# Second weights split in the first phase, pads stored after the dispatch, shared inner size 384: an attention and mixture-of-experts block

### What does this kernel compute?

```
# 32 x 64 tokens of 256; everything float32
x = x + tanh(g_xattn) * attention(layernorm(x), ctx, mask)      # softmax(q ctx^T / 16) ctx
h = layernorm(x)
shared = silu_and_mul(h @ shared_w1.T) @ shared_w2.T             # inner size 352
probs  = softmax(h @ gate_w.T)                                   # 16 experts
combine = probs at its 6 largest experts, 0 elsewhere
gate_up = einsum('th,eoh->teo', h, w1)                           # inner size 176
moe = einsum('te,tei,ehi->th', combine, silu_and_mul(gate_up), w2)
out = x + tanh(g_ffn) * (moe + shared)
```

### What was edited?

The raw second weights and their low part W2l get memory of their own, so the load no longer waits for the last readout and is put into two halves among the first phase's loads; the splits are spread over the last two groups and the first expert tiles. Buffers of the first phase (probs, ctx_in and others) move over parts of the ring and of y. The 16 pad stores now wait until all dispatches have landed, still ahead of the load of tile 12 in SyncE's program. The shared inner size is padded from 352 to 384, with zeros written once into W1s. TensorE's waits for the shared results and the low second weights come one tile later.

```diff
@@ -18,9 +18,9 @@
 IR = I // IC
 KA, KB = 112, 64
 Q2 = 4
-Q2_ORDER = (2, 0, 1, 3)
 SI = 352
 SC = -(-SI // P)
+SIP = SC * P
 W1C = KC * 2 * I
 ROW = D + E + 16
 IDC = D + E
@@ -39,11 +39,6 @@
 C_IDENT, C_IOTA, C_TRI, C_K128, C_ID1, C_PAD, C_END = 0, 128, 256, 384, 400, 416, 417
 PIECES = E
 NDISP = G * TOPK * 16
-
-
-def srows(c):
-
-    return min(P, SI - c * P)
 
 
 def sparse_block(nc, x, ctx_n, ctx_t, mask, gates, gate_w, w1, w1s, w2, w2s, consts, sel, out):
@@ -77,7 +72,10 @@
         tokens = allocator(over)("tokens", [P, U, ROW])
         over.close()
         rows = [sb("rows_0", [P, G, ROW])]
-        sb("tokens_rest", [P, U - G, ROW])
+
+
+        probs, probsT, ctx_in = sb("probs", [P, G, P]), sb("probsT", [P, G, P]), sb("ctx_in", [P, G, D])
+        sb("tokens_rest", [P, (U - G) * ROW - 2 * G * P - G * D])
         rows.append(sb("rows_1", [P, G, ROW]))
         token_ids = tokens[:, :, :].bitcast(u32)
         pad_rows = sb("pad_rows", [P, ROW])
@@ -90,7 +88,10 @@
         over.close()
         x2T.append(sb("x2T_1", [P, KC * GT]))
         y = sb("y", [P, G, D])
-        y_rings += [sb("y_more", [P, G, D]), y]
+        over = ExitStack()
+        y_rings += [allocator(over)("y_over_ctxT", [P, G, D]), y]
+        over.close()
+        ctxT_in = sb("ctxT_in", [P, G, KC, P])
         chosen = sb("chosen", [P, 2, G, E], f16)
         places = sb("places", [P, G, 8])
         place_ids = sb("place_ids", [P, 2, G, 8], u32)
@@ -103,13 +104,10 @@
         first = ExitStack()
         sb = allocator(first)
 
-        probs, probsT = sb("probs", [P, G, P]), sb("probsT", [P, G, P])
-        ctx_in, ctxT_in = sb("ctx_in", [P, G, D]), sb("ctxT_in", [P, G, KC, P])
         xn, xnT = sb("xn", [P, G, D]), sb("xnT", [P, G, KC, P])
         mask_words = sb("mask_words", [BT, T, P // 4], i32)
         mask_in = mask_words[:, :, :].bitcast(u8)
         bias, selector_r = sb("bias", [BT, T, P], f32r), sb("selector_r", [BT, P], f32r)
-        sb("spacer", [P, 384])
         x_in = sb("x_in", [P, 2, G, D])
         gate_w_in = sb("gate_w_in", [P, KC, E])
         any_valid, selector = sb("any_valid", [BT, T]), sb("selector", [BT, P])
@@ -126,19 +124,19 @@
         prefix = sb("prefix", [P, 2, 8 + E])
         full, used = sb("full", [P, E]), sb("used", [P, E + 1])
         tile_of = sb("tile_of", [P, 8])
-        sb("spacer_2", [P, 4900])
-        W1s = sb("W1s", [P, KC, 2 * SI])
+        sb("spacer", [P, 192])
+        W1s = sb("W1s", [P, KC, 2 * SIP])
         W2s = sb("W2s", [P, SC, D])
         hid_s = sb("hid_s", [P, SC, GT])
-        first.close()
-
-
-        later = ExitStack()
-        sb = allocator(later)
         over = ExitStack()
         raw2 = allocator(over)("raw2", [P, E, IC, D])
         over.close()
         W2l = sb("W2l", [P, E, IC, D], f32r)
+        first.close()
+
+
+        later = ExitStack()
+        sb = allocator(later)
         W2h = sb("W2h", [P, E, IC, D], f32r)
         gated, hidden = sb("gated", [P, 2, I]), sb("hidden", [P, 2, I])
         hTh, hTl = sb("hTh", [P, 2, IC, P], f32r), sb("hTl", [KA, 2, P], f32r)
@@ -308,15 +306,12 @@
                 sp.dma_start(sums[1][at:at + 2 * P, :].rearrange("(t p) d -> p t d", p=P),
                              y[:, 2 * h:2 * h + 2, :]).then_inc(shared_stored[h], 16)
 
-            def load_second():
-
-                sp.wait_ge(readout_done, NGRP)
-                for h in range(2):
-                    to, of = raw2[:, 8 * h:8 * h + 8, :, :], w2[:, 8 * h:8 * h + 8, :]
-                    for dst, src in ((to[0:IR, :, 0, :], of[:, :, 0:D]), (to[IR:KA, :, 0, :], of[0:KA - IR, :, D:2 * D]),
-                                     (to[0:KB, :, 1, :], of[KA - IR:IR, :, D:2 * D]),
-                                     (to[KB:2 * KB, :, 1, :], of[KA - IR:IR, :, D:2 * D])):
-                        sp.dma_start(dst, src).then_inc(raw2_in[h], 16)
+            def load_second(h):
+                to, of = raw2[:, 8 * h:8 * h + 8, :, :], w2[:, 8 * h:8 * h + 8, :]
+                for dst, src in ((to[0:IR, :, 0, :], of[:, :, 0:D]), (to[IR:KA, :, 0, :], of[0:KA - IR, :, D:2 * D]),
+                                 (to[0:KB, :, 1, :], of[KA - IR:IR, :, D:2 * D]),
+                                 (to[KB:2 * KB, :, 1, :], of[KA - IR:IR, :, D:2 * D])):
+                    sp.dma_start(dst, src).then_inc(raw2_in[h], 16)
 
             load_x(0)
             for dst, src in ((const[:, :], consts), (mask_words[:, :, :], mask), (selector[:, :], sel),
@@ -325,7 +320,8 @@
             load_ctxT(0)
             load_ctx(0)
             load_x(1)
-            sp.dma_start(W1s[:, :, :], w1s).then_inc(w1s_in, 16)
+            sp.dma_start(W1s[:, :, :].rearrange("p c (q n) -> p c q n", q=2)[:, :, :, 0:SI],
+                         w1s.rearrange("p c (q n) -> p c q n", q=2)).then_inc(w1s_in, 16)
             sp.dma_start(W2s[:, :, :].rearrange("p c n -> p (c n)"), w2s).then_inc(w2s_in, 16)
             for m in range(0, 2):
                 load_piece(m)
@@ -354,15 +350,14 @@
             store_shared(0, 0)
             store_shared(0, 1)
             load_ctxT(3)
-            load_piece(12)
-            load_piece(13)
+            for m in range(12, 16):
+                load_piece(m)
             load_ctx(3)
             store_x2(2)
-            load_piece(14)
-            load_piece(15)
+            load_second(0)
             store_shared(1, 0)
             store_shared(1, 1)
-            load_second()
+            load_second(1)
             store_x2(3)
             store_shared(2, 0)
             store_shared(2, 1)
@@ -387,7 +382,10 @@
                     store_pads()
 
             def store_pads():
+
+
                 sp.wait_ge(pad_at_made, 1)
+                sp.wait_ge(dispatched[1], NDISP * 2)
                 pad_regs = [sp.alloc_register(f"pad_at_{e}") for e in range(E)]
                 sp.load(pad_regs, pad_at[0:1, 0:E])
                 for e in range(E):
@@ -396,7 +394,6 @@
 
             def all_rows_placed():
 
-                sp.wait_ge(dispatched[1], NDISP * 2)
                 sp.wait_ge(pads_stored, 16 * (5 + E))
 
             slot_tiles(sp, step, lambda i: turn_values(sp, i, 0, 1, E * CAP), before_late=all_rows_placed)
@@ -502,12 +499,11 @@
                 if c == 1:
                     wait(pe, s_out_made, 2 * g)
                 wait(pe, s_act_made, 3 * g + c - 1)
-                r = srows(c)
-                for dst, at in [((gate_ps[c % 2], 0), (up_ps[c % 2], SI))[q] for q in parts]:
+                for dst, at in [((gate_ps[c % 2], 0), (up_ps[c % 2], SIP))[q] for q in parts]:
                     for k in range(KC):
-                        a = slice(at + c * P, at + c * P + r)
+                        a = slice(at + c * P, at + (c + 1) * P)
                         tok = slice(k * GT, (k + 1) * GT)
-                        end = nc.tensor.matmul(dst[0:r, :], W1s[:, k, a], x2T[g % 2][:, tok],
+                        end = nc.tensor.matmul(dst, W1s[:, k, a], x2T[g % 2][:, tok],
                                                start=k == 0, stop=k == KC - 1)
                 if 1 in parts:
                     end.then_inc(s_up_done, 1)
@@ -525,8 +521,8 @@
                 if h == 0 and c == SC - 1:
                     pieces += [(1, c1) for c1 in range(SC)]
                 for t, c1 in pieces:
-                    r, tok = srows(c1), slice((2 * h + t) * P, (2 * h + t + 1) * P)
-                    end = nc.tensor.matmul(outs_ps[h][:, t, :], hid_s[0:r, c1, tok], W2s[0:r, c1, :],
+                    tok = slice((2 * h + t) * P, (2 * h + t + 1) * P)
+                    end = nc.tensor.matmul(outs_ps[h][:, t, :], hid_s[:, c1, tok], W2s[:, c1, :],
                                            start=c1 == 0, stop=c1 == SC - 1)
                 if c == SC - 1:
                     end.then_inc(s_down_done, 1)
@@ -602,8 +598,8 @@
                     transpose_rows(0, 0, 0)
                 if not static or j + 1 < ST:
                     transpose_rows(j + 1, (k + 1) % U, i + (k + 1) // U)
-                if static and j == 0:
-                    pe.wait_ge(s_out_made, 2 * NGRP)
+                if static and j == 1:
+                    pe.wait_ge(s_out_made, 2 * NGRP - 1)
                 if not static or j < ST:
                     e = experts[k]
                     pe.wait_ge(c_xTl_made, j + 1)
@@ -615,8 +611,9 @@
                                             W1l[:, bass.ds(e, 1), c, :].rearrange("p e n -> p (e n)"),
                                             c == 0, c == KC - 1)
                     end.then_inc(c_up_done, 1)
-                if static and j == 1:
+                if static and j == 2:
                     pe.wait_ge(low2_made, E // Q2)
+                    pe.wait_ge(s_out_made, 2 * NGRP)
                 if (not static) or 1 <= j <= ST:
                     k1 = (k - 1) % 2
                     pe.wait_ge(c_hidden_made, j)
@@ -693,8 +690,7 @@
 
             def shared_tanh(g, c):
```

(48 more changed lines are left out.)

### What did one profiled run look like?

The page is one execution under the profiler, slowest core; times in us unless marked ns, Lnnn a source line. Parts: engine busy times, 40 slices in busy tenths (PEclk is TensorE's granted clock), DMA queues, the critical chain, the costliest instruction groups (busy, mean ns, idle before and its releaser), DMA issues.

```text
span 436.7 us, 8992 instructions
## 1 busy us (share of the span) xinstructions
PE 357.4 (82%) x2147; PEld 310.3 (71%) x2148; DVE 307.9 (70%) x1002; ACT 196.5 (45%) x561; POOL 276.7 (63%) x211
## 2 busy tenths in 40 slices
PE   0879879979979759789899898989989898998100
PEld 0656466566574449789899898989989898997100
DVE  4765895785767957758688686877878687786044
ACT  1422516226213635546465565655656565565000
POOL 0000677777777887787788676776867677676400
PEclk9986988979969889989999999999999999999555
DMA  8579567774499588488898787786878878775598
GB/s 231 183 246 339 215 201 273 248 259 158 141 264 295 200 280 302 97 150 145 142 151 152 127 141 130 126 139 111 145 119 137 142 115 141 116 114 59 103 397 316
DMA packets 59913, 80.24 MB, mean 184 GB/s; under 512 B 6770, under 2 KB 51956, under 8 KB 59894
## 3 DMA queue, kind: packets, MB, share of 16 engines
q0 software_dynamic: 20592, 28.72, 38.1%
q1 hardware_dynamic: 39302, 51.30, 38.0%
HBM read 40.00 MB, written 39.99 MB: 183 GB/s over the span
## 4 chain that ended last, share of the span: by engine, by line
PE 64%; DMA 10%; SPq 8%; DVE 7%; issue 5%; POOL 2%; ACT 2%; POOLq 0%; DVEq 0%
PE bank L422 8%; PE bank L424 7%; PE bank L423 7%; PE bank L510 5%; PE bank L597 5%; DMA sum_x<-x_in 4%; SPq L319 3%; DMA part<-sum_z 3%; PE bank L637 3%; PE bank L640 3%; PE bank L641 3%; PE bank L638 3%; PE bank L639 3%; PE bank L624 3%; PE bank L625 2%
## 5 line engine op out<-in xcount | busy, mean ns | idle before, releaser
L1132 POOL DMA_INDIRECT slots<-rows,place_ids x96 | 105.4, 1098 | 74.1 <-issue 73.2
L422 PE MATMUL bank<-W1h,xTh 128*128 x222 | 82.1, 370 | 5.0 <-DVE xTl L1083 5.0
L424 PE MATMUL bank<-W1h,xTl 128*128 x222 | 72.5, 327 | 0.0
L423 PE MATMUL bank<-W1l,xTh 128*128 x222 | 72.3, 326 | 0.0
L780 ACT ACTIVATE gated<-bank 128x176 f32<-128x176 f32 x111 | 35.3, 318 | 67.2 <-PE bank L424 67.2
L1083 DVE TENSOR_TENSOR xTl<-bank,xTh 128x256 fp32r<-128x256 f32 x111 | 47.1, 425 | 16.9 <-ACT xTh L771 13.8
L1094 DVE SCALAR_TENSOR_TENSOR gated<-gated,bank 128x176 f32<-128x176 f32 x111 | 37.5, 338 | 26.6 <-ACT gated L780 26.3
L1097 DVE SCALAR_TENSOR_TENSOR hidden<-gated,tokens,bank 128x176 f32<-128x176 f32 x111 | 44.1, 397 | 16.1 <-DVE gated L1094 0.3
L597 PE MATMUL bank<-const,tokens 128*128 128x128 f32 x222 | 43.1, 276 | 14.2 <-issue 10.6
L771 ACT CAST xTh<-bank 128x256 fp32r<-128x256 f32 x111 | 41.8, 378 | 14.7 <-PE bank L597 14.5
L422 PEld LDWEIGHTS bank<-W1h,xTh 128*128 128x128 f32 x222 | 42.5, 191 | 6.7 <-issue 5.3
(11 more groups left out here) (157 smaller groups left out, 825.6 us busy)
## 6 DMA issues: line engine op xcount, KB each, us to landing
tokens<-slots SPq DMA_DIRECT2D x111, 144.0 KB, 2.5
raw<-in_w SPq DMA_DIRECT2D x16, 352.0 KB, 5.6
slots<-pad_rows SPq DMA_DIRECT2D x17, 144.0 KB
x_in<-in_x SPq DMA_DIRECT2D x4, 512.0 KB, 6.1
ctxT_in<-in_ctx_t SPq DMA_DIRECT2D x4, 512.0 KB, 5.1
ctx_in<-in_ctx_n SPq DMA_DIRECT2D x4, 512.0 KB, 3.9
sum_x<-x_in SPq DMA_DIRECT2D x4, 512.0 KB, 4.1
sum_z<-pad_rows SPq DMA_DIRECT2D x1, 2048.0 KB
```

What stands on the lines that cost most here:

```text
L422: nc.tensor.matmul(dst, lh, rh, start=start, stop=False)
L423: nc.tensor.matmul(dst, lh, rl, start=False, stop=False)
L424: return nc.tensor.matmul(dst, ll, rh, start=False, stop=stop)
L1132: nc.gpsimd.indirect_dma_start(out=slots, out_offset=bass.IndirectOffsetOnAxis(ap=place_ids[:, g % 2, t, r:r + 1], axis=0), in_=rows[g % 2 ...
```

### How fast was the old version?

| what | value |
|---|---|
| median of 3 runs | 439.25 us |
| the profiled execution's own time | 438.61 us |
| its span | 436.7 us |
| TensorE matmul busy | 357.4 us (82%) |
| VectorE busy | 307.9 us (70%) |
| ScalarE busy | 196.5 us (45%) |
| GpSimd busy | 276.7 us (63%) |
| mean granted TensorE clock | 0.914 of full speed |

### What did the forecast say?

GpSimd's dispatches were taken to set the time. Dispatches ending at about 174 us plus 16.8 us put the restart near 191 us, 4 us later; 439.25 + 4 to 5 gave 443.5 us, range 439 to 450 us.

### Faster or slower?

Slower: a run takes 1.9% more time than it did.

The kernel after takes 448.2 us, the median of 4 runs (447.88 to 448.59), against 439.91 us before, timed beside it: a ratio of 1.0192, with a 95% interval of 1.0168 to 1.0216. That is 8.3 us slower. The profiled span is 446.1 us, 9.4 us more than before.

The account below looks back on a forecast made before the run.

Parts of the forecast that it names:

- the bound: Before TensorE's restart: GpSimd's 96 dispatches, 45.6 to 179.9 us, then scatter 0 and tile 12's load, set the time.
- the one-for-one step: From the restart at 186.8 us TensorE is busy nearly throughout, so shifting the restart moves the end equally.
- the cost term: Between last dispatch and tile 12: landing 3.5, address read 2.46, 16 pad issues 8.2, load 2.60; 16.8 us in all.
- the 1 to 2 us by which the pads' traffic might delay it: At tile 12's load: the pads' 2.3 MB in the same queue may delay it by 1 to 2 us more.
- the gain term: In GpSimd's dispatches: spreading VectorE's eight subtractions ends them 4 to 7 us earlier, at about 174 us.
- the 6.9 us: In GpSimd's dispatches: one took 7.89 us instead of 0.98; spread subtractions should return most of 6.9 us.
- The forecast of "slower": Whole kernel: 443.5 us, slower, with chance 0.72, against 0.16 for within 0.5% and 0.12 for faster.

### Why the time rose twice as much as predicted

**The main cause.** The change makes the 16 pad stores wait for the last dispatch, and in SyncE's program they stand before the load of tile 12, the load TensorE is waiting for. Call the start of TensorE on tile 12 the restart. That wait alone costs the kernel about 11 us, and 10.2 to 10.3 us of them are a later restart: with only this wait added to the kernel before, the ratio was 1.0251 (449.95 us), and with only this wait taken out of the changed kernel it was 0.9941 (437.25 us), where the whole change has 1.0192. In the changed kernel the last dispatch starts at 177.59 us and TensorE restarts at 195.60 us, 18.0 us later; without the wait it restarts at 185.33 us, 7.8 us after the start of the same dispatch. The kernel before restarted at 186.76 us, and with the wait alone added to it at 196.97 us.

**Right: the bound and the one-for-one step.** The prediction said that GpSimd's dispatches (the 96 indirect DMAs that write the rows to their experts' places), and what follows the last of them, set the restart, and that a shift of the restart moves the end with it. From the restart to the end of the span it is 249.9 us before (436.7 - 186.76), 250.5 after, 250.1 without the wait, 250.8 with the wait alone, 249.7 without the low part and 250.6 and 251.3 with the eight subtractions in one row. Only the kernel with the pads moved to tile 48 leaves this line, with 257.2 us, for its second wait.

**Right in total, by luck in its parts: the cost term.** It summed landing, address read, 16 issues and the load behind the end of the last dispatch to 16.8 us. The last dispatch ended at 178.57 us and the restart came at 195.60 us, which is 17.0 us. The parts were off by up to 2 us each and cancelled: the landing came 1.5 us after the end of the instruction, not 3.5 us, the address read took 1.0 us and not 2.5, while the issues took 9.3 us and not 8.2 (all 16 took 8.9 us in the kernel before; the price per store had been read from 13 of them), and a second read, of the next 12 tiles' addresses, took 1.7 us and had not been counted. The load itself took 2.74 us where 2.60 was summed, so the 1 to 2 us by which the pads' traffic might delay it did not show. Added in full they would have given 444.3 to 445.3 us; the forecast of 443.5 us took in almost nothing of them.

**Wrong: the gain term.** The step that failed is "the dispatches end 4 to 7 us earlier, at about 174 us". They ended at 178.57 us, 1.3 us earlier than before (179.91), and the missing 4.6 us are the difference between the predicted restart (191 us) and the measured one. The mis-sized term is what the spread subtractions give back; a late start of the dispatches, which the sum did not have, adds to it.
- The spread subtractions do not give back most of the 6.9 us. The reading behind that figure was too simple: in the kernel before the eight subtractions were a run of six and, 2 us later, a run of two, and each held up a dispatch (start us, us, engine):

```profile
148.55 6.89 DVE L999 TENSOR_TENSOR W2l<-raw,W2h 112x1024 fp32r<-112x1024 f32 x6
157.50 2.36 DVE L999 TENSOR_TENSOR W2l<-raw,W2h 112x1024 fp32r<-112x1024 f32 x2 [2.06 <-ACT W2h L715]
...
148.40 7.89 POOL L1132 DMA_INDIRECT slots<-rows,place_ids  x1 [0.30 <-issue]
157.87 2.83 POOL L1132 DMA_INDIRECT slots<-rows,place_ids  x1 [0.30 <-issue]
```

 Spread over four pairs, they are cheaper but far from free. Each pair still holds up one dispatch; in the changed kernel these are

```profile
136.32 2.97 POOL L1127 DMA_INDIRECT slots<-rows,place_ids  x1 [0.30 <-issue]
...
147.26 2.14 POOL L1127 DMA_INDIRECT slots<-rows,place_ids  x1 [0.30 <-issue]
...
150.99 2.07 POOL L1127 DMA_INDIRECT slots<-rows,place_ids  x1 [0.30 <-issue]
...
157.21 2.17 POOL L1127 DMA_INDIRECT slots<-rows,place_ids  x1 [0.30 <-issue]
```

 (start us, us, engine), 9.35 us for four dispatches that take 0.97 us each when undisturbed, so 5.5 us lost. With the subtractions left out altogether, none of these was long, and the 96 dispatches spanned 124.5 us instead of 130.3. Before, they spanned 133.3 us. So of some 8.8 us lost to the subtractions before the change, 3.0 us came back, and 5.8 us stayed. That the spreading brought the 3.0 us back is not shown: with all eight in one row again, on the changed kernel without the wait, the dispatches spanned 129.0 us, less than with the pairs, and the time was no longer (ratio 0.9886, against 0.9941 with the pairs). In the kernel before they stood in rows of six and two and cost more, and what made that difference stays open. It was not the traffic of the second weights' load, which had landed by 147.3 us, before the dispatch of 7.89 us began, and taking the quarters in the old order, on the changed kernel, did not bring the long dispatch back.
- The dispatches began 1.7 us later (47.3 against 45.6 us). The trace shows the first group's readout matmuls end 1.0 us later in the changed kernel, at the head of that. Matmuls simply take longer there: those of the next group's scores take 1.22 us for four against 0.71, with the granted clock at 1.00, full speed, in both traces from 28 to 30 us. On one chip three variants of the changed kernel began at 46.8 to 47.5 us, and the kernel before with only the wait added at 45.4; on another chip two variants of the changed kernel began at 45.7 us, with the short matmuls. So whether the change causes the late start stays open.

**What the miss was worth.** The prediction had 4 to 7 us back. With 3.0 us back and no late start, the sum would have been 439.25 + 16.8 + (179.9 - 3.0) - 186.8 = 446.2 us, so the mis-sized gain is most of the error, and the 1.7 us are the rest: 447.9 us, against a measured 448.2 (a rise of 8.7 us by this sum from 439.25; the kernel before, timed beside it, took 439.91 us, so 8.3 us were measured). The forecast of "slower" was right, by its main mechanism; its size was not.

**The rest of the change.** Without the wait it was worth 0.6% (ratio 0.9941, 0.9922 to 0.9960): the restart came 1.4 us earlier and the span was 1.3 us shorter. The first 12 tiles' 3 us earlier start fell into TensorE's wait for the dispatches. Neither the padded shared size nor the earlier load of the second weights was tried alone; the padded matmuls take 614 ns each, 615 before.

### What carries over to other kernels?

When a change hangs a block of work on a late event, look at what stands behind that block in the same engine's program: here a load that the critical engine waited for stood behind 16 stores that nobody needed for another 36 tiles. Before moving such a block further down, count how far the loads really run ahead, by the releases of their buffers: with GpSimd a ring behind, moving the pads to tile 48 still cost TensorE 6.1 us. And do not book a whole long stall as gain when the work that causes it is only moved: price what the moved pieces will still block, best by a run without them. Nor is a stall that shrank proof that moving the work shrank it: put the work back in one row on the changed kernel and look.

### What did the runs show of the hardware?

In these traces a GpSimd indirect DMA instruction that runs into VectorE subtractions with both inputs in SBUF ends about 0.85 us after a subtraction does. In the changed kernel a pair started at 136.09 us and took 2.36 us, to 138.45, and the dispatch started at 136.32 us ended at 139.29; the pair from 149.86 to 152.21 us held a dispatch to 153.06:

```profile
136.09 2.36 DVE L991 TENSOR_TENSOR W2l<-raw,W2h 112x1024 fp32r<-112x1024 f32 x2
149.86 2.35 DVE L991 TENSOR_TENSOR W2l<-raw,W2h 112x1024 fp32r<-112x1024 f32 x2
```

In the kernel before, the run of six ended at 155.44 us and its dispatch at 156.29. The shorter subtractions for the first weights do the same on a small scale: two of them ended at 147.26 us there, and the dispatch that began at 146.70 us ended at 148.10. With the subtractions of the second weights removed none of the dispatches was above 1.66 us. It is the dispatch that gets longer: the subtractions took 1.21 to 1.23 us each in every trace. A dispatch that begins just before the subtractions is not safe, nor always held: the one at 148.40 us, 0.15 us ahead of the run of six, took 7.89 us, and the one at 147.50 us, 0.04 us ahead of the row of eight, took 0.97 us.

The Trainium skill, page "SBUF — State Buffer", section "Who interferes with whom", says that a VectorE instruction with two SBUF inputs contends with a GpSimd instruction that reads SBUF. The traces agree that the two contend. The same section tells of a probe in which tensor_tensor did not stall a DMA issued by GpSimd; here, with indirect DMAs, it did, and the measurement decides. For VectorE's two-port modes, which it says tensor_tensor does not have, the section has the shared ports held for the whole of one instruction. Here one dispatch outlasted six subtractions in a row (7.89 us) in the kernel before, while in the row of eight, on the changed kernel, one got through per pair, and no run here explains that difference.
